# Forming the weighted Wh products on VectorE, straight from PSUM, in a graph attention kernel

## What was changed

In the second pass VectorE multiplies Wh where it lies in PSUM, both products and the denominators' column in one step `multiply(q)`; ScalarE's copy to SBUF and POOL's two multiplications are gone, and with them the semaphores `wh_copied` and `den_done`. TensorE, which waited for ScalarE's copy before it wrote a Wh bank again, now waits for the products made of it.

```diff
@@ -135,7 +135,6 @@
         var = sb("var", [P, SUB], F32)
         rstd = sb("rstd", [P, SUB], F32)
         shift = sb("shift", [P, SUB], F32)
-        wh = [t[:].rearrange("p s (h d) -> p s h d", h=H) for t in (y1, y2)]
         aw, wabs = y2[:, 0:2, :], y2[:, 2:2 + KT, :]
 
 
@@ -174,12 +173,12 @@
         wsum_done, wsum_ready, xmax_done = sem("wsum_done"), sem("wsum_ready"), sem("xmax_done")
         x_turned, xt_act, xt_dve = sem("x_turned"), sem("xt_act"), sem("xt_dve")
         rows_made, rows_copied, rows_turned, slr_copied = sem("rows_made"), sem("rows_copied"), sem("rows_turned"), sem("slr_copied")
-        wh_done, wh_copied = sem("wh_done"), sem("wh_copied")
+        wh_done = sem("wh_done")
         peak_ready, peak_turned, top_ready = sem("peak_ready"), sem("peak_turned"), sem("top_ready")
         smax_done, smax_copied, aggr_begun = sem("smax_done"), sem("smax_copied"), sem("aggr_begun")
         drop_ready, near_ready, fac_ready = sem("drop_ready"), sem("near_ready"), sem("fac_ready")
         carg_ready, cn_ready = sem("carg_ready"), sem("cn_ready")
-        product_done, den_done, head_ready, parts_ready = sem("product_done"), sem("den_done"), sem("head_ready"), sem("parts_ready")
+        product_done, head_ready, parts_ready = sem("product_done"), sem("head_ready"), sem("parts_ready")
         own_ready, bytes_ready = sem("own_ready"), sem("bytes_ready")
         mask_landed = [sem(f"mask_landed{i}") for i in range(2)]
         mask_free = sem("mask_free")
@@ -345,15 +344,6 @@
                 nc.gpsimd.tensor_tensor(rstd[:], var[:], half[:], ALU.pow).then_inc(rstd_ready, 1)
 
 
-            pool.wait_ge(fac_ready, 1)
-            for q in range(NB):
-                pool.wait_ge(wh_copied, q + 1)
-                if q >= 2:
-                    pool.wait_ge(parts_ready, q - 1)
-                for i in range(2):
-                    last = nc.gpsimd.tensor_tensor(products(q)[:, i, :, :, 0:DK], wh[q % 2],
-                                                   fac[:, i, q].unsqueeze(3).to_broadcast([P, SUB, H, DK]), ALU.mult)
-                last.then_inc(product_done, 1)
             with pool.Fori(0, NB) as c:
                 inverse_root(c)
 
@@ -440,7 +430,7 @@
                     if s == 0 and q == 1:
                         pe.wait_ge(slr_copied, NB)
                     if s == 0 and q >= 2:
-                        pe.wait_ge(wh_copied, q - 1)
+                        pe.wait_ge(product_done, q - 1)
                     for kk in range(KT):
                         last = nc.tensor.matmul(wh_bank(q)[:, s, :], x_turn(q)[:, kk, s * P:(s + 1) * P], wts[:, kk, :],
                                                 start=kk == 0 and s % 2 == 0, stop=kk == KT - 1, skip_group_check=True)
@@ -468,7 +458,7 @@
                 project(q, range(SUB))
             pe.wait_ge(smax_copied, 1)
             unit(0, 0, ((5, 6), (7,), (), ()))
-            pe.wait_ge(wh_copied, NB)
+            pe.wait_ge(product_done, NB)
             for h in range(1, H):
                 unit(0, h)
             with pe.Fori(1, NB - 1) as c:
@@ -549,15 +539,8 @@
                 act.wait_ge(rows_made, q + 1)
                 nc.scalar.copy(rows[:, q * BLK:(q + 1) * BLK], row_bank(q)[0:RW, :]).then_inc(rows_copied, 1)
 
-            def copy_wh(q):
-                act.wait_ge(wh_done, q + 1)
-                if q >= 2:
-                    act.wait_ge(product_done, q - 1)
-                nc.scalar.copy(wh[q % 2], wh_bank(q).rearrange("p s (h d) -> p s h d", h=H)).then_inc(wh_copied, 1)
-
             def heads_of(q):
                 act.wait_ge(product_done, q + 1)
-                act.wait_ge(den_done, q + 1)
                 for i in range(2):
                     last = nc.scalar.copy(parts[:, q, :, :, i, 0:DK1], products(q)[:, i])
                 last.then_inc(head_ready, 1)
@@ -580,12 +563,8 @@
             act.wait_ge(carg_ready, 1)
             nc.scalar.activation(cn[:], cn[:], ACT.Exp, scale=-0.8).then_inc(cn_ready, 1)
 
-            copy_wh(0)
-            copy_wh(1)
             for q in range(NB):
                 heads_of(q)
-                if q + 2 < NB:
-                    copy_wh(q + 2)
                 compare_block(*divmod(q + 4, NB))
             for q in range(4, NB):
                 compare_block(1, q)
@@ -814,11 +793,17 @@
                                          smax[:, 0:H].unsqueeze(1).to_broadcast([P, NB * SUB, H]), ALU.add))
             nc.vector.tensor_scalar(cn[:], cn[:], 0.0, None, ALU.max).then_inc(carg_ready, 1)
 
-            def weigh_den(q):
-                nc.vector.tensor_scalar(products(q)[:, :, :, :, DK], near[:, :, q], WIDE1, None, ALU.mult).then_inc(den_done, 1)
-
-            weigh_den(0)
-            weigh_den(1)
+            def multiply(q):
+                nc.vector.tensor_scalar(products(q)[:, :, :, :, DK], near[:, :, q], WIDE1, None, ALU.mult)
+                dve.wait_ge(wh_done, q + 1)
+                for i in range(2):
+                    last = nc.vector.tensor_tensor(products(q)[:, i, :, :, 0:DK], wh_bank(q).rearrange("p s (h d) -> p s h d", h=H),
+                                                   fac[:, i, q].unsqueeze(3).to_broadcast([P, SUB, H, DK]), ALU.mult)
+                last.then_inc(product_done, 1)
+
+            dve.wait_ge(fac_ready, 1)
+            multiply(0)
+            multiply(1)
             cast_adj(0, 2)
             for q in range(NB):
                 dve.wait_ge(head_ready, q + 1)
@@ -828,13 +813,12 @@
                 last.then_inc(parts_ready, 1)
                 if q + 2 < NB:
                     dve.wait_ge(parts_ready, q + 1)
-                    weigh_den(q + 2)
+                    multiply(q + 2)
                 cast_adj(*divmod(q + 3, NB))
                 if q == 1:
                     dve.wait_ge(own_ready, 1)
                     add_own(0)
                 if q % 2 == 1:
-                    dve.wait_ge(wh_done, q + 1)
                     pair(0, 0, q // 2)
             pair(0, 1, 0)
             cast_adj(1, 3)
```

## The program it belongs to

```python
# x: (4096, 256) f32, adj: (4096, 4096) int32, W: (256, 256), a_l, a_r: (4, 64)
mask = adj + eye(4096) > 0
Wh = (x @ W).reshape(4096, 4, 64)
sl = einsum('nhd,hd->nh', Wh, a_l)
sr = einsum('nhd,hd->nh', Wh, a_r)
e = leaky_relu(sl[:, :, None] + sr.T[None, :, :], negative_slope=0.2)
e = where(mask[:, None, :], e, -inf)
alpha = nan_to_num(softmax(e, axis=2))
out = einsum('nhm,mhd->nhd', alpha, Wh).reshape(4096, 256)
return layernorm(x + elu(out), eps=1e-5)
```

## Where the time went without the edit

| | before |
|---|---|
| time, median of 3 (us) | 644.4 |
| the profiled execution: time, span (us) | 644.19, 642.4 |
| VectorE (DVE) busy | 568.3 us, 88% |
| TensorE (PE) busy | 546.4 us, 85% |
| ScalarE (ACT) busy | 545.0 us, 85% |
| GpSimd (POOL) busy | 54.4 us, 8% |
| mean granted clock of TensorE | 0.946 |

### Its profile

How to read it: one execution, slowest core, us unless ns; L and a number is a source line. 1 busy time by engine, 2 the same in 40 slices (tenths; PEclk the granted TensorE clock), 3 DMA queues, 4 the chain that set the end, 5 groups by cost and what they waited for, 6 DMA issues and landing times.

```text
span 642.4 us, 21024 instructions
## 1 busy us (share of the span) xinstructions
PE 546.4 (85%) x8455; PEld 522.8 (81%) x8455; DVE 568.3 (88%) x916; ACT 545.0 (85%) x951; POOL 54.4 (8%) x38
## 2 busy tenths in 40 slices
PE   4995755989979978997899789979998989997991
PEld 2464655989979978997899789879998989997991
DVE  3567999898898999899989999899989998989983
ACT  1578398987899979999799979997999799989952
POOL 2017572000000000000000000000000000001000
PEclk9999697999979989998999899989999889998996
DMA  7765577897769877877977687678976989512000
GB/s 247 245 183 148 164 190 207 213 181 116 182 182 194 206 174 164 206 189 168 218 202 190 166 197 187 177 165 201 213 196 177 177 194 193 103 31 66 4 2 33
DMA packets 122391, 106.81 MB, mean 166 GB/s; under 512 B 72632, under 2 KB 85432, under 8 KB 122300
## 3 DMA queue, kind: packets, MB, share of 16 engines
q1 hardware_dynamic: 118080, 101.28, 67.3%
q10 hardware_dynamic: 4224, 4.19, 2.0%
HBM read 84.41 MB, written 4.26 MB: 138 GB/s over the span
## 4 chain that ended last, share of the span: by engine, by line
issue 84%; PE 5%; ACT 4%; DVE 3%; DMA 2%; POOL 1%; SPq 0%; POOLq 0%; ACTq 0%; DVEq 0%
ACT sgn L492 2%; PE acc L424 2%; DVE store_parts L826 1%; DMA bits<-in_x 1%; PE acc L387 1%; DMA mask<-adj_by 1%; ACT store_parts L562 1%; PE tb L402 1%; POOL store_parts L354 1%; PE acc L445 1%; PE acc L402 0%; POOL scratch L354 0%; DVE bits L677 0%; DVE mask L653 0%; ACT y L536 0%
## 5 line engine op out<-in xcount | busy, mean ns | idle before, releaser
L387 PE MATMUL acc<-store_parts,bits 128*128 128x130 f16 x8192 | 489.1, 224 | 72.1 <-DVE bits L677 51.2
L387 PEld LDWEIGHTS acc<-store_parts,bits 128*128 128x128 fp8e4 x8192 | 483.8, 100 | 78.0 <-issue 78.0
L506 ACT ACTIVATE sgn<-slb,slr 128x512 int8<-128x512 f32 x674 | 428.1, 721 | 4.7 <-ACT y L536 4.7
L677 DVE SCALAR_TENSOR_TENSOR bits<-sgn,mask 128x1024 uint32<-128x1024 uint32 x128 | 161.3, 1260 | 28.2 <-ACT sgn L506 21.5
L663 DVE TENSOR_SCALAR sgn<-slb,nsr 128x512 uint8<-128x512 f32 x286 | 123.4, 480 | 0.0
L683 DVE TENSOR_SCALAR bits<-bits 128x1024 uint32<-128x1024 uint32 x128 | 91.0, 711 | 0.3
L640 DVE TENSOR_SCALAR adj_by<-adj_in 128x2048 uint8<-128x2048 int32 x64 | 78.3, 1223 | 0.0
L521 ACT ACTIVATE scratch<-acc,cn 128x130 f32<-128x130 f32 x128 | 46.1, 363 | 9.7 <-PE acc L387 9.7
L345 POOL TENSOR_TENSOR rstd<-var,half 128x4 f32<-128x4 f32 x8 | 9.7, 1211 | 526.3 <-DVE var L740 526.3
L492 ACT ACTIVATE sgn<-slb,slr 128x512 int8<-128x512 f32 x64 | 40.4, 711 | 0.0
L530 ACT ACTIVATE y<-y 128x1024 f32<-128x1024 f32 (+2 forms) x9 | 8.7, 962 | 33.5 <-DVE y L713 33.5
(11 more groups left out here) (72 smaller groups left out, 185.3 us busy)
## 6 DMA issues: line engine op xcount, KB each, us to landing
adj_in<-in_adj SPq DMA_DIRECT2D x128, 512.0 KB, 4.9
slb<-sl_rows SPq DMA_DIRECT2D x32, 256.0 KB, 4.6
bits<-in_x SPq DMA_DIRECT2D x8, 512.0 KB, 8.9
xin<-in_x SPq DMA_DIRECT2D x8, 512.0 KB, 5.2
out<-y ACTq DMA_DIRECT2D x8, 512.0 KB, 4.1
mask<-adj_by SPq DMA_TRANSPOSE x128, 4.8
wts<-in_L_gnn_W SPq DMA_DIRECT2D x1, 256.0 KB, 2.8
y<-in_L_gnn_a_l SPq DMA_DIRECT2D x1, 128.0 KB, 4.0
```

What stands on the lines that cost most here:

```text
L387: last = nc.tensor.matmul(acc[:, bank, col:col + PW], by[i][:, q, b, s, :], parts[:, QB * k + q, b, h, i, :], start=first, stop=final, ski ...
L506: last = nc.scalar.activation(to[:, q, b, :], slb[:, h, :], ACT.Sign, bias=slr[:, QB * k + q, b, H + h:H + h + 1])
L677: nc.vector.scalar_tensor_tensor(out=pairs[k][1], in0=sgn[:, k, :], scalar=FLIP, in1=m, op0=ALU.bitwise_xor, op1=ALU.bitwise_and).then_inc ...
```

## Measured

Change in run time: -1.5%.

| | before | after |
|---|---|---|
| time, median (us) | 644.66 (4 runs, 643.84 to 644.95) | 634.66 (4 runs, 632.98 to 636.37) |
| ratio, 95% interval | | 0.9847 [0.9819, 0.9875] |
| the profiled execution: time, span (us) | 644.19, 642.4 | 634.91, 633.1 |
| mean granted clock of TensorE | 0.946 | 0.952 |

What follows compares the result with a forecast made beforehand. VectorE ends the second pass and, with ScalarE, paces the rest. Its work stays about even (19 us off, 19 on); some 7 us of waiting gained, against 1 us each at two blocks, gives about 5 us: 639.5 us, between 637.0 and 643.0.

Steps and rivals of the forecast that it cites:

- the products are paid for by what POOL no longer stretches: Second pass, VectorE: subtractions lose 10.8 us, maskings 5, shifts 3.2, together 19 us; sixteen products from PSUM add 19 us.
- VectorE's work even: Second pass: 19 us less of subtractions, maskings and shifts against 19 us of added products leaves VectorE's work about even.
- some 7 us of waiting: Second pass: VectorE's waiting is the gain, some 7 us, 6.0 of them for the first rounded block.
- new waits on TensorE's projections of blocks 5 and 7: Second pass: TensorE projects these blocks only after a quarter of the sums, so VectorE should wait 1 us for each.
- ScalarE's 8 us of copies: Second pass: ScalarE loses 8 us of copies as the round trip through ScalarE and POOL goes.
- the way to slower: Second pass: products from PSUM with a broadcast factor cost 1.75 us, not 1.2; 9 us more, about 648 us; slower 0.10.
- The wait at the start: Second pass: VectorE's wait for the first rounded block, 6.0 us of some 7 us of waiting to be gained.

## Review

### Why the time fell twice as far as forecast

**The main cause.** The second pass of the opening is VectorE's own work and waiting laid end to end, and its length goes into the time one for one: in four of five profiled kernels the rest took 532.1 to 532.7 us while the pass went from 57 to 69 us. The change shortened the pass by 8.8 us, 65.95 to 57.12. VectorE's idle time fell by 6.3 us (7.13 to 0.85), since no product goes to ScalarE, POOL and back any more; its busy time fell by 2.5 us, although 18.8 us of products came to it, because its other instructions lost 20.5 us of stretching, the time by which a row is longer when it meets POOL's work. Putting POOL's sixteen multiplications back beside the changed kernel, with nothing in the pass waiting for them, made the kernel 12.1 us slower (646.8 us): VectorE's rows in the pass grew by 12.1 us and the pass by 11.4.

**Right: the products are paid for by what POOL no longer stretches.** The forecast took 19 us off subtractions, maskings and shifts and added 19 us of products at 1.2 us each. Measured: 10.7, 5.0 and 3.1 us off, 18.8 us on, 1.22 us a product. The price from a PSUM copy of half the size and from undisturbed rows held. The Trainium skill, page "SBUF — State Buffer", section "Who interferes with whom", states that a VectorE instruction with two SBUF inputs contends with a POOL instruction that reads SBUF, while one with at most one SBUF input outside the two-port modes does not. The traces agree: the subtraction has two SBUF inputs and averaged up to 2.39 us beside POOL and 1.24 without; the product, with Wh in PSUM, took 1.22 us with POOL beside it and without.

**Wrong: the size, in two terms.** The forecast was a pass about 5 us shorter, 639.5 us with 637.0 as the lower end; 634.66 was measured. First, it called VectorE's work even, and VectorE's busy time fell by 2.5 us. It left out the row that sets the diagonal, stretched to 2.39 us and now 0.69, worth 1.7 us, and it added whole row lengths where neighbouring rows overlap, worth 0.8. Second, of some 7 us of waiting it took back 2, 1 us each for new waits on TensorE's projections of blocks 5 and 7, which come only after a quarter of the first head's sums; it gave no row for the 1 us. The waits were 0.1 us and none, VectorE's whole idle time was 0.85 us, and 6.3 of the old 7.13 us became gain. These two terms, 2.5 and 1.3 us, are the missing 3.8 us of the pass.

That the second term came to nothing hung on the length of a quarter, and was in part luck. In the kernel after, the first quarter took 5.53 us, at a mean granted clock of 0.67 (between its levels, 0.5 for 1.2 GHz and 1.0 for 2.4) after TensorE had stood 5.2 us, and the projection of block 5 ended just as VectorE was free; the next took 3.79 us at 1.00. With ScalarE's copies put back the first quarter took 6.44 us at 0.57, after 8.6 us of standing, and the projection ended 0.87 us after VectorE was free. What is left of the 10.0 us lies outside the pass: it began 0.6 us sooner, in work that the change leaves alone (that mark fell between 43.1 and 44.8 us in the runs without extra POOL work), and the medians are 0.7 us further apart than the two profiled executions.

**What reading PSUM is worth.** With the products on VectorE but ScalarE's copies put back, POOL idle, the kernel took 640.24 us: over half of the gain was lost, though VectorE's work stayed the same, a product from SBUF costing what one from PSUM costs, 1.22 us. VectorE waited 4.1 us for three of the copies, not because ScalarE was full (before the second and third it had stood 9.3 and 4.1 us) but because each copy comes between the end of a projection and the product. The forecast counted ScalarE's 8 us of copies as relief; their worth is in this hop. The two profiled executions are 6.7 us apart; 3.9 of these lie in the pass, and why the rest after the pass took 3.1 us more in that one execution stays open.

**Not so: the way to slower.** The forecast's way to about 648 us was a product of 1.75 us, if PSUM or the broadcast factor slowed it; it took 1.22 us.

**The wait at the start.** VectorE had waited 6.0 us for the first rounded block. With only the first two blocks multiplied by VectorE in the old kernel, the time was 641.05 us, 3.6 us less than before and about a third of the gain: the pass had 4.6 us less waiting and 3.0 us less stretching, for 4.8 us of products.

### What to carry to other kernels

When POOL helps a busy VectorE, compare the helped engine's rows with and without POOL beside them: here POOL was busy 41 us in the pass to spare VectorE 19 us, stretched it by 20.5 and added a round trip. A product that reads its large operand from PSUM ran beside POOL undisturbed here, and it also saves the copy and the wait for it. When you sum a pass, take every stretched row of the engine that paces it, small ones too, and measure the pass between marks that both traces have.

### What the runs showed of the hardware that was not expected

What POOL caught was not a fixed instruction: it was whichever instruction that can be caught came next after POOL had begun. In the old kernel the byte cast (int32 to uint8, one SBUF input) began just before POOL and kept 1.22 us, and looked immune. In the run that put POOL's multiplications back beside the changed kernel, POOL began ahead of it, and nine casts averaged 2.22 us, six of them near 2.72, each of these ending about 1.1 us after POOL's multiplication. The products from PSUM in between were not caught (1.22 us); no run shows what sets the cast apart from them. The other way round POOL paid too: its multiplication took 1.90 us beside products from PSUM and 2.47 to 2.67 us on average beside the subtractions.
